# Graph attention layer with an MLP: the fc2 bias added by VectorE to the x2 rows instead of by matmuls on TensorE

### What does this kernel compute?

```python
# x: 8192 x 512 float32, adj: 8192 x 8192 int32, a 64-wide attention head, MLP 512 -> 1024 -> 512
h = layernorm(x, ln1_g, ln1_b)
Wh = h @ W
e = f_src[:, None] + f_dst[None, :]              # f_src, f_dst: Wh times the halves of a
e = where(e >= 0, e, 0.2 * e)
att = softmax(where(adj > 0, e, MASK_VAL), axis=1)
x = x + (att @ Wh) @ fc_w.T + fc_b
h2 = layernorm(x, ln2_g, ln2_b)
m = gelu(h2 @ fc1_w.T + fc1_b, approximate=False)
m = m @ fc2_w.T + fc2_b                          # fc2_b: 512 values, the bias in question
return x + m
```

### What was edited?

The two bias matmuls of each half are dropped, and the first fc2 matmul of a bank starts the accumulation. The bias is instead loaded once, as 128 equal rows of 512 float32 (`bias_rows`, 256 KB in SBUF), and VectorE adds these rows to each tile's slot at steps 24 and 26 of a half, after the slot has been normalised (steps 14 and 16) and before the fc2 result is added (step 35). The preparation of `bias3` by VectorE, its load and its semaphores go.

```diff
+ADD_BIAS_AT = (24, 26)
-ROW3_AT = 14
-BIAS3_AT = 16
+BIAS_ROWS_AT = 16
...
-        row3 = part(26, 2)[0:3, :]
-        tail3 = part(24, 1).bitcast(BF16)[0:3, :]
-        bias3 = part(44, 1).bitcast(BF16)
-        ones3 = part(45, 1)[:, 2 * NT:].bitcast(BF16)[:, 0:P]
+        bias_rows = part(24, 2)
...
-                if k == ROW3_AT:
-                    sp.wait_ge(weights_made, NT // WT)
-                    sp.dma_start(row3, fc2_b.broadcast_to([3, D])).then_inc(row3_in, 16)
+                if k == BIAS_ROWS_AT:
+                    sp.wait_ge(row_ps, 1)
+                    sp.dma_start(bias_rows, fc2_b.broadcast_to([P, D])).then_inc(bias_in, 16)
...
                     if ib == 0:
                         sp.wait_ge(fcw_made, 1)
-                        sp.wait_ge(bias3_made, 1)
...
-                if q == BIAS3_AT:
-
-                    dve.wait_ge(row3_in, 16)
-                    dve.memset(ones3, 1.0).then_inc(bias_chain, 1)
-                    dve.memset(bias3, 0.0).then_inc(bias_chain, 1)
-                    for p3 in range(3):
-                        dve.tensor_copy(tail3, row3).then_inc(bias_chain, 1)
...
-                    dve.sem_inc(bias3_made, 1)
...
+            def add_bias(n, t):
+                dve.wait_ge(bias_in, 16)
+                slot = x2[n % NS][:, t, :]
+                dve.tensor_tensor(slot, slot, bias_rows, ALU.add).then_inc(bias_added, 1)
+
             def finish_rows(n):
                 dve.wait_ge(y_ps, n + 1)
+                dve.wait_ge(bias_added, n * TS + TS)
...
                         if c == XN_AT[t]:
                             normalise(n, t)
+                        if c == ADD_BIAS_AT[t]:
+                            add_bias(n, t)
...
             def fc2(n, h):
                 if h == 0:
                     pe.wait_ge(y_made, n * TS + TS)
-                    if n == 0:
-                        pe.wait_ge(bias3_made, 1)
-                    for t in range(TS):
-                        pe.matmul(ps_y[t][:, :], ones3, bias3, start=True, stop=False)
                 pe.wait_ge(m_made, n * HT + (h + 3))
...
                         ins = pe.matmul(ps_y[t][:, :], m[:, h % 2, cut], wt[:, h, :],
-                                        start=False, stop=(h == HT - 1 and i == 2))
+                                        start=(h == 0 and i == 0), stop=(h == HT - 1 and i == 2))
```

More of the change, by code:

```diff
@@ L213, in gat_layer @@
         full_made = sem("full_made")
-        row3_in = sem("row3_in")
+        bias_in = sem("bias_in")
+        bias_added = sem("bias_added")
         row_ps = sem("row_ps")
@@ L265, in gat_layer @@
         bias_chain = sem("bias_chain")
-        bias3_made = sem("bias3_made")
         fc_ps = sem("fc_ps")
```

### What did one profiled run look like?

One profiled execution on the slowest core, in us unless ns is written; L12 is line 12 of the kernel. 1 busy time (PEld: TensorE's weight loads), 2 busy tenths in 40 slices (PEclk: granted clock), 3 DMA queues, 4 the chain that ended last, 5 costly groups with the idle time before them and its releaser, 6 DMA issues.

```text
span 1751.1 us, 27849 instructions
## 1 busy us (share of the span) xinstructions
PE 1662.7 (95%) x10350; PEld 1252.2 (72%) x10382; DVE 1528.4 (87%) x2375; ACT 1326.7 (76%) x1778; POOL 347.9 (20%) x350
## 2 busy tenths in 40 slices
PE   6977778999999999999999999999999999999998
PEld 5974435777777777777777777777777777777787
DVE  7869899998989999999999899999999998989822
ACT  3546588888888888888888888888888888888732
POOL 1130101222222121222221222221211222222222
PEclk9976589999999999999999999999999999999999
DMA  5515566565665666565656566566666565666410
GB/s 203 195 56 202 196 219 217 196 199 193 193 213 193 211 193 219 196 211 192 213 180 209 187 207 212 194 208 198 210 203 210 193 202 189 195 210 193 145 49 25
DMA packets 90977, 329.49 MB, mean 188 GB/s; under 512 B 11157, under 2 KB 11349, under 8 KB 88794
## 3 DMA queue, kind: packets, MB, share of 16 engines
q1 hardware_dynamic: 90842, 327.71, 56.5%
HBM read 310.86 MB, written 16.81 MB: 187 GB/s over the span
## 4 chain that ended last, share of the span: by engine, by line
PE 89%; DVE 6%; issue 2%; DMA 1%; ACT 1%; SPq 0%; DVEq 0%; POOLq 0%; POOL 0%; ACTq 0%; PEldq 0%
PE bank L915 22%; PE bank L899 21%; PE bank L837 13%; PE bank L838 13%; PE bank L847 8%; PE bank L797 3%; PE bank L880 3%; DVE arena L673 2%; PE bank L888 2%; PE bank L783 1%; PE bank L861 1%; DVE arena L663 1%; PE bank L910 1%; DMA arena<-in_fc_wt 1%; DMA arena<-in_adj_tiles 1%
## 5 line engine op out<-in xcount | busy, mean ns | idle before, releaser
L462 ACT ACTIVATE mpos<-arena 128x1024 fp32r<-128x1024 bf16 x512 | 543.0, 1061 | 286.2 <-PE bank L847 181.2
L673 DVE SCALAR_TENSOR_TENSOR arena<-arena 128x1024 bf16<-128x1024 int32 x512 | 694.1, 1356 | 22.9 <-DVE arena L685 7.1
L663 DVE TENSOR_SCALAR arena<-arena,negd 128x512 bf16<-128x512 f32 x1024 | 485.3, 515 | 74.6 <-ACT mneg L463 70.6
L463 ACT ACTIVATE mneg<-arena 128x1024 fp32r<-128x1024 bf16 x512 | 535.8, 1047 | 0.0
L837 PE MATMUL bank<-mpos,wpos 128*128 128x512 f32 x1024 | 456.6, 446 | 43.7 <-ACT mneg L463 25.2
L838 PE MATMUL bank<-mneg,wneg 128*128 128x512 f32 x1024 | 413.9, 404 | 0.0
L402 POOL TENSOR_TENSOR m_lo<-arena,m_hi 128x256 fp32r<-128x256 f32 x256 | 222.3, 868 | 900.2 <-ACT m_hi L481 899.2
L837 PEld LDWEIGHTS bank<-mpos,wpos 128*128 128x128 f32 x1024 | 199.6, 195 | 119.0 <-issue 38.4
L838 PEld LDWEIGHTS bank<-mneg,wneg 128*128 128x128 f32 x1024 | 200.7, 196 | 44.9 <-issue 14.4
L915 PE MATMUL bank<-fc_hi,m_hi 128*128 128x512 f32 x512 | 227.6, 445 | 3.0 <-PE bank L847 2.5
L915 PE MATMUL bank<-fc_lo,m_hi 128*128 128x512 f32 x512 | 201.5, 394 | 0.0
(11 more groups left out here) (112 smaller groups left out, 1590.7 us busy)
## 6 DMA issues: line engine op xcount, KB each, us to landing
arena<-in_adj_tiles SPq DMA_DIRECT2D x512, 512.0 KB, 3.5
xin<-in_x SPq DMA_DIRECT2D x16, 1024.0 KB, 4.9
arena<-in_x SPq DMA_DIRECT2D x32, 512.0 KB, 5.7
out<-arena SPq DMA_DIRECT2D x32, 512.0 KB, 5.5
arena<-s_dram SPq DMA_DIRECT2D x16, 256.0 KB, 4.7
arena<-in_fc_wt SPq DMA_DIRECT2D x2, 2048.0 KB, 9.4
arena<-in_w SPq DMA_DIRECT2D x1, 128.0 KB
arena<-in_w_t SPq DMA_DIRECT2D x1, 128.0 KB
```

The costliest lines, as they stand in the source:

```text
L462: act.activation(mpos[:, k % RM, :], src, ACT.Relu, scale=2.0).then_inc(masks, 1)
L463: act.activation(mneg[:, k % RM, :], src, ACT.Relu, scale=-2.0).then_inc(masks, 1)
L663: ins = dve.tensor_scalar(sign_ring[:, k % RS, u * BLK:(u + 1) * BLK], s_bc[:, ib % 2, :], negd[:, j:j + 1], 0.5, ALU.is_ge, ALU.subtract)
L673: dve.scalar_tensor_tensor(out=sign_ring[:, k % RS, :], in0=adj_ring[:, k % RA, :], scalar=0.0, in1=sign_ring[:, k % RS, :], op0=ALU.is_gt ...
```

### How fast was the old version?

| what | value |
|---|---|
| median of 3 runs | 1752.34 us (1751.87 to 1757.49) |
| profiled execution: time, span | 1752.89 us, 1751.1 us |
| TensorE (PE) busy | 1662.7 us, 95% of the span |
| VectorE (DVE) busy | 1528.4 us, 87% |
| ScalarE (ACT) busy | 1326.7 us, 76% |
| GpSimd (POOL) busy | 347.9 us, 20% |
| chain that ended last | PE 89%, DVE 6%, issue 2%, DMA 1%, ACT 1% |
| ACT's mpos (L462) waiting for PE (L847), 500 to 1600 us | 141.6 us, 135 times |
| DVE's mask signs (L663) waiting for ACT (L463), 500 to 1600 us | 53.8 us, 56 times |
| DVE making `bias3` in the first block | 183.22 to 188.55 us |
| DVE busy from 150 to 200 us | 47.08 us |

### Faster or slower?

The kernel now needs 0.52% less time.

The changed kernel takes 1741.47 us (median of 5 runs, 1739.33 to 1751.46) against 1752.34 us before. The ratio is 0.9948 with a 95% interval of 0.9929 to 0.9967: 0.5% faster, between 6 and 12 us. The profiled execution took 1739.33 us.

What follows compares the result with a forecast made beforehand. The prediction took TensorE work to bound the kernel almost throughout, with VectorE and ScalarE running ahead, held back by the ring of masks. 1752.3 - 10.6 (pairs) - 4 (preparation) + 2.5 (given back) = 1740.2 us, between 1733 and 1751.

Steps and rivals of the forecast that it cites:

- The price of a pair, 0.33 us, times 32: TensorE, two bias matmuls dropped in each of 32 halves: 0.33 us a pair, all on the path, 10.6 us saved.
- The preparation, 4 us of its 5.3: VectorE's three-part bias preparation removed: 4 us of 5.3 counted, since the following wait for the masks' inputs may eat some.
- VectorE hardly idles: Stretch holding the bias preparation: VectorE said to have hardly any idle time, the ground for counting 4 us of 5.3.
- The additions, 0.62 us each: 64 bias additions put on VectorE: about 0.62 us each, 40 us in all, none by itself on TensorE's path.
- 2.5 us given back: Loss over the whole run taken for the additions delaying VectorE by 1.24 us in each half: 2.5 us.
- the hand-over from the low half of h2 to fc1: VectorE's low half of h2 to TensorE's first fc1 matmuls: tightest seen, 1.84 us to spare, about 0.3 expected left.
- The slower rival: VectorE too full in epilogue stretches: 15 later blocks each wait 1.5 us, 22 us paid, kernel 1760 us; slower, chance 0.09.

### Why was the prediction right?

The prediction was 1740 us between 1733 and 1751, with 0.76 on faster; 1741.5 us came. The main cause of the gain is the one named: TensorE sets the pace and has a pair of matmuls less in each of 32 halves. With those pairs alone left out of the kernel before, it took 1740.5 us instead of 1751.8, ratio 0.9953, as much as the whole change gains, and a block of 32 steps went from 95.48 to 94.84 us. That the total came within 1.3 us of the forecast is partly luck: with the terms as measured the sum is 1745 us, as worked out below.

**The price of a pair, 0.33 us, times 32.** Right. It was read as the difference between two like places of one timeline, with and without the pair, 0.99 against 0.66 us; the experiment gave 0.32. The busy time of the pair's row, 12.1 us or 0.38 us a half, or two matmuls at the 0.23 us by which others follow each other, 0.46 us, would have given another figure.

**The preparation, 4 us of its 5.3.** The prediction counted 4 us for the operations that no longer make the three-row bias on VectorE in the first block. This term was mis-sized. With them alone left out, the kernel took 1750.7 against 1751.8 us, ratio 0.9991 with an interval from 0.9973 to 1.0009, so 1.1 us, which may be nothing. VectorE's 5.2 us were there at step 17 and gone at step 22. "VectorE hardly idles" showed that VectorE was busy, not that it released what ended the stretch: the load of the fc2 weights, with the adjacency of step 22 behind it, waits for TensorE to finish with the buffer that it fills, and with TensorE's granted clock at 0.58 to 0.66 there the load goes out 65.0 to 65.5 us after the first masked signs, with or without the preparation. Only when the clock was higher did its removal count, by about 2.5 us. In the two profiled executions, of the kernel before and of the changed one, step 22 begins 75.8 and 70.8 us after the first masked signs, at a clock of 0.62 and of 0.85; 2.4 of these 5 us came with the clock alone, since the kernel without the pairs, its preparation kept, had them at a clock of 0.78.

**The additions, 0.62 us each, and 2.5 us given back.** An addition takes 0.69 us busy and delays the next operation by 0.61 us (532.32 to 532.93 us in the timeline). The Trainium skill, "VectorE: DVE Perf Modes", section "The TRN2 errata", gives (N + 151) / 0.96 ns for a float32 addition of two tensors; for 512 that is 691 ns, and the trace agrees with its 690. The price of 0.62 us was right. The prediction took 2.5 us for what the additions give back over the run. It was 0.28 us a block, about 4 us over 15 blocks, and it is shown: without the additions a block takes 94.82 us, with them at steps 24 and 26 95.10 us. The size, 2.5 us against 4.2, came near without having been worked out; the place was not the one named. The prediction named the hand-over from the low half of h2 to fc1, 1.84 us to spare, expected 0.3 us to be left, and it held with 1.26 us. The one that broke was not on its list: the copy of the transposed heads on ScalarE, 0.73 us ahead of its matmul before. Leaving out the pairs, which brings TensorE there earlier, left 0.40 us of that; the first addition made the copy 0.51 us later and left 0.06 us. The addition does not touch the heads. It stands one step before their sums in VectorE's list, so the sums and the next masked signs come later, ScalarE takes up the masks later, and its copy is in line behind them.

**The slower rival, VectorE too full at 96% busy.** It did not come about. VectorE was busy for 1038.8 of 1100 us, and ScalarE's waits for VectorE rose from 38.5 to 66.1 us, but with the additions at steps 26 and 27, the same work placed behind the copy, a block took 94.81 us, as without them, though ScalarE waited 71.9 us for VectorE there. Of the rise from 38.5 us, 14.4 us come with leaving out the pairs alone (52.9 us). That the ring of four mask steps absorbs the load is the likely reason, not tested by itself.

**What stays open.** With the additions at steps 26 and 27, 4 us should be gained over the changed kernel; the medians, 1741.5 us for both, do not show it, and runs of one kernel differ by 12 to 22 us, as far as the traces show in the first 330 us. The terms measured, 32 x 0.32 = 10.2 us for the pairs and 1.1 us for the preparation less 15 x 0.28 = 4.2 us, make 7.1 us, within the interval of 6 to 12 us but under the median difference of 10.9 us. The rest is not explained by any term. The profiled executions differ by 13.6 us (spans of 1751.1 and 1737.5 us): 6.9 us lie before the first of the recurring fc2 groups (329.45 and 322.56 us), 5.3 us in the fourteen blocks after it and 1.4 us in the end. So half of that difference comes from the start, where TensorE's granted clock differed. The mean clock over the whole run goes with the time in the changed kernel, 0.972 to 0.977 in the four runs up to 1742.8 us and 0.968 in the one of 1751.5 us. Whether the change also shifts how the clock is granted in the first block was not tried.

### What carries over to other kernels?

Price a removed operation by the difference between two like places of one timeline, one with it and one without. Before calling removed work on a busy engine a gain, ask which wait ends the stretch, and on whose semaphore: a buffer that TensorE frees set the time here. When work is added to an engine that has room on average, look in the lists of all engines behind it for the hand-over with the least to spare, and put the work after that; one or two steps decided 0.28 us of 95 a block.

### What did the runs show of the hardware?

An addition of 128x260 float32 on VectorE (the sum of the heads) took 832 ns in the mean before and 416 ns after, though nothing of it was changed. In the trace before, it takes 0.97 us while GpSimd is at its subtraction, in the changed one 0.42 us after GpSimd has ended:

```profile
541.87 0.75 POOL L402 TENSOR_TENSOR m_lo<-arena,m_hi 128x256 fp32r<-128x256 f32 x1 [5.08 <-ACT m_hi L481]
541.93 0.97 DVE L702 TENSOR_TENSOR arena<-arena 128x260 f32<-128x260 f32 x1
```

```profile
533.88 0.85 POOL L398 TENSOR_TENSOR m_lo<-arena,m_hi 128x256 fp32r<-128x256 f32 x1 [4.78 <-ACT m_hi L477]
...
535.34 0.42 DVE L680 TENSOR_TENSOR arena<-arena 128x260 f32<-128x260 f32 x1
```

The Trainium skill, "SBUF — State Buffer", section "SBUF: two separate sides", says that a VectorE operation with two SBUF inputs and a GpSimd one that reads SBUF hold the ports that they share one at a time. This trace agrees: the operation that overlaps takes 0.55 us longer, where the subtraction had 0.69 us still to run. The new additions are not needed for the shorter time: with only the pairs left out of the kernel before the mean is 558 ns, and in the changed kernel without the additions 523 ns. The same operation costs more or less as the engines shift against each other.
